# Splitting weights into float16 parts: two operations at the end of 20 items, or one inside each of 40, and a new order where two layers meet

### Which function is being tuned?

```python
x = x + _L0_xattn_ref(ctx_1024, _layernorm(x), ...)   # 16 heads, softmax over 512 + 256 keys
x = x + _L0_ffn_ref(_layernorm(x), w_gate, w_in, w_out)
    # logits = x @ w_gate.T ; top 2 of 8 ; gates = softmax of the two
    # for e in range(8): y += gates[:, e] * ((x @ w_in[e].T) @ w_out[e].T)
x = x + _L1_xattn_ref(_layernorm(x), ctx_1024, ...)
x = x + _L1_ffn_ref(_layernorm(x), router_w, router_b, w1, b1, w2, b2, ln_w, ln_b)
    # logits = x @ router_w.T + router_b ; top 2 ; for e: y += cw * (gelu(x @ w1[e].T + b1[e]) @ w2[e].T + b2[e])
```

### What was edited?

The split of a weight becomes two steps, `weight_part(2i)` the cast and `weight_part(2i+1)` the subtraction. From item 15 on each item without a `pair_AB` holds one step, ahead of `maximum(n, 1)`: 40 steps in items 15 to 59. `w_in` comes first, then `w_out`, then `w1` and `w2`. The transposes of the parts follow one item behind the subtraction, and the loads of `w1`, `w2` and `b2d` move from items 48 to 50 to items 37 to 39. Behind the items, each project comes right after the attend and products that cover its wait, DVE adds an item before it makes the low part of the next, normalises the first half of the tokens before the last item is added, and PE transposes that half between two products. Two `context_T` move ahead of the routing. In the second mixture `router(1)` and `route(1)` move ahead of `down(0, 0, 0)` and of the second hidden half, and 18 of 32 filler transposes go.

```diff
--- before.py
+++ after.py
@@ -19,9 +19,8 @@
 ITEMS = HEADS * B
 PAIR_ITEMS = 2 * B
 E, FF = 8, 512
-W_OUT_ITEM = 40
-W_IN_ITEM = W_OUT_ITEM + 8
-W1_ITEM = W_IN_ITEM + 8
+PART_ITEM = 15
+PART_STEPS = 5 * E
 E_VECTOR = 5
 FT = FF // P
 LN_EPS = 1e-5
@@ -268,6 +270,8 @@
 
             return 6 if p == 1 else PAIR_ITEMS * (p - 1) + 4
 
+        free_items = [n for n in range(PART_ITEM, ITEMS) if n not in {pair_AB_item(p) for p in range(1, NPAIR)}]
+        part_steps = dict(zip(free_items, range(PART_STEPS)))
         pairs_T = {pair_T_item(p): p for p in range(1, NPAIR)}
         pairs_AB = {pair_AB_item(p): p for p in range(1, NPAIR)}
 
-                e = n - W_IN_ITEM
+                e = n - B - 4 * E - 1
                 if e in (0, 1):
                     load(sp, w1n[:, e, :, :], w1_v[:, e, :, :], w1_loaded[e])
                     load(sp, w2n[:, e, :], w2_v[:, e, :], w2_loaded[e])
-                if W_OUT_ITEM < n <= W_OUT_ITEM + E:
-                    w_out_T(n - W_OUT_ITEM - 1)
-                if W1_ITEM < n <= W1_ITEM + 4:
-                    expert_T(*divmod(n - W1_ITEM - 1, 2))
+                k = part_steps.get(n - 1, -1)
+                if 2 * E <= k < 4 * E and k % 2:
+                    w_out_T(k // 2 - E)
+                if k >= 4 * E and k % 2:
+                    expert_T(*divmod(k // 2 - 2 * E, 2))
                 if e == 2:
...
+
+            def x0_high(c):
+                act.wait_ge(normT_copied, c + 1)
+                nc.scalar.copy(xTh[:, 512 * c:512 * c + 512], xT[:, 512 * c:512 * c + 512]).then_inc(x0_high_ready, 1)
+
+            moe0_high(0)
+            norm_T(0, 0, bank(0))
+            x0_high(0)
+            moe0_high(1)
             act.wait_ge(setup1_made, 1)
             nc.scalar.copy(wgT[:, :, :], bank(6, 0, 2 * E).rearrange("p (a n) -> p a n", a=2)).then_inc(setup1_copied, 1)
-
-            for c in range(2):
-                norm_T(c, c, bank(c))
-                act.wait_ge(normT_copied, c + 1)
-                nc.scalar.copy(xTh[:, 512 * c:512 * c + 512], xT[:, 512 * c:512 * c + 512]).then_inc(x0_high_ready, 1)
+            context_T(0)
+            norm_T(1, 1, bank(1))
+            x0_high(1)
+            context_T(1)
             gate_tanh(0)
             act.wait_ge(gates_ready, 1)
...
             for t in range(6):
                 scale_experts(t)
-            context_T(0)
-            context_T(1)
             scale_experts(6)
...
-                hidden(e, s, 0, range(2))
-                if e == 1:
-                    gate_tanh(1)
-                hidden(e, s, 0, range(2, FT))
+                hidden(e, s, 0)
                 if e == 0:
                     norm_T(3, 1, bank(7))
                     x_high(1)
+                    gate_tanh(1)
-            def parts(src, high, low, s):
-
-                link(nc.vector.tensor_copy(high, src))
-                nc.vector.tensor_tensor(low, src, high, ALU.subtract).then_inc(s, 1)
+            def weight_part(k):
+
...
+                if k % 2:
+                    dve.wait_ge(w_part_high_ready, k // 2 + 1)
+                    nc.vector.tensor_tensor(low, src, high, ALU.subtract).then_inc(s, 1)
+                else:
+                    nc.vector.tensor_copy(high, src).then_inc(w_part_high_ready, 1)
@@ -870,6 +900,8 @@
                     queries_low(n + 1)
                 if n in pairs_AB:
                     pair_AB_low(pairs_AB[n])
+                if n in part_steps:
+                    weight_part(part_steps[n])
                 maximum(n, 1)
@@ -882,23 +914,6 @@
                     attended_low(n - LAG)
                 if n > LAG:
                     accumulate(n - LAG - 1)
-                if W_OUT_ITEM <= n < W_IN_ITEM:
-                    e = n - W_OUT_ITEM
...
-                    parts(w_out_sb[:, e, :], w_out_part(e, 0), w_out_part(e, 1), w_out_parts_ready)
-                if W_IN_ITEM <= n < W1_ITEM:
...
-            for n in range(ITEMS - 4, ITEMS):
-                if n + 1 < ITEMS:
-                    attended_low(n + 1)
-                accumulate(n)
-                tile_pair_stats(n)
-                if n == ITEMS - 3:
-                    half_variances(0, LN_EPS, norm_var_ready)
-            half_variances(1, LN_EPS, norm_var_ready)
+            n = ITEMS - 4
+            accumulate(n)
+            attended_low(n + 1)
+            tile_pair_stats(n)
+            accumulate(n + 1)
+            tile_pair_stats(n + 1)
+            half_variances(0, LN_EPS, norm_var_ready)
+            attended_low(n + 2)
+            accumulate(n + 2)
+            tile_pair_stats(n + 2)
             dve.wait_ge(moe0_made, 2)
-            for c in range(2):
-                dve.wait_ge(norm_rstd_ready, c + 1)
-                normalise(c, x_cur, norm_ready)
+            dve.wait_ge(norm_rstd_ready, 1)
+            normalise(0, x_cur, norm_ready)
+            attended_low(n + 3)
+            accumulate(n + 3)
+            tile_pair_stats(n + 3)
+            half_variances(1, LN_EPS, norm_var_ready)
+            moe0_low(0)
+            x0_low(0)
+            dve.wait_ge(norm_rstd_ready, 2)
+            normalise(1, x_cur, norm_ready)
+            moe0_low(1)
+            x0_low(1)
@@ -961,14 +996,6 @@
                 nc.vector.tensor_tensor(gates[:, :, :], hit[:, 0, :, :], hit[:, 1, :, :], ALU.add).then_inc(gates_ready, 1)
                 dve.wait_ge(gates_ready, k + 1)
 
-            for c in range(2):
-                dve.wait_ge(moe0_high_ready, c + 1)
-                nc.vector.tensor_tensor(moe0l[:, 4 * c:4 * c + 4, :], bank(2 + c).rearrange("p (e n) -> p e n", e=4),
...
@@ -1130,13 +1157,12 @@
                 low_hidden(e, 0, static, range(0 if e else 2, FT, 2))
                 if static and s == 0:
                     x_low(1)
+                    route(1, bank(7, 0, NT * E).rearrange("p (t e) -> p t e", t=NT))
                 else:
                     add_expert(e - 1, 1, static)
                 if static and s == 1:
                     add_b2(0)
                 low_hidden(e, 1, static)
-                if static and s == 0:
-                    route(1, bank(7, 0, NT * E).rearrange("p (t e) -> p t e", t=NT))
                 if static and s == 1:
                     add_b2(1)
                 add_expert(e, 0, static and s == 0)
@@ -1356,46 +1410,26 @@
             for n in range(ITEMS - 3, ITEMS):
                 for half in range(2):
                     attend(n, half)
+                e = 2 * (n - ITEMS + 3)
                 if n == ITEMS - 3:
-                    w_in_out(0)
-                project(n - 1)
-                if n < ITEMS - 1:
-                    w_in_out(2 * (n - ITEMS + 3) + 1)
-                    w_in_out(2 * (n - ITEMS + 3) + 2)
-            w_in_out(5)
-            project(ITEMS - 1)
-            for e in range(6, E):
+                    project(n - 1)
                 w_in_out(e)
-
...
-            norm_T(4, 0, bank(0))
+                if n == ITEMS - 1:
+                    norm_T(4, 0, bank(0))
+                w_in_out(e + 1)
+                project(n)
+            w_in_out(6)
+            w_in_out(7)
+            setup1()
+            context_T(0)
+            context_T(1)
             norm_T(8, 1, bank(1))
             pe.wait_ge(setup1_copied, 4)
             router(0, bank(6))
             pe.wait_ge(moe0_low_ready, 2)
             pe.wait_ge(x0_low_ready, 2)
             pe.wait_ge(head_added, 2 * ITEMS)
+            pe.wait_ge(setup1_copied, 6)
-            for b in range(B):
-                if b >= 2:
-                    pe.wait_ge(setup1_copied, b + 3)
-                for i in range(CT):
-                    last = transpose(bank(4 + b % 2, i * P, (i + 1) * P), ctx_sb[:, b, i, :])
-                last.then_inc(setup1_made, 1)
+            for b in range(2, B):
+                context_T(b)
             norms_T1(0)
                 if first:
-                    pe.wait_ge(gelu_ready, 8)
-                    keep_clock(16, 6)
                     pe.wait_ge(gates_ready, 2)
                     pe.wait_ge(b2_loaded, 16 * NT)
                     transpose(ps[0:NT * E, 7, 0:P], gates[:, :, :].rearrange("p t e -> p (t e)")).then_inc(gatesT_made, 1)
@@ -1563,12 +1591,12 @@
@@ -1563,12 +1591,12 @@
                 up(0, 0, 0)
                 keep_clock(8, 4)
                 norm_T(16, 1, bank(7))
-                keep_clock(8, 4)
+                keep_clock(6, 4)
+                pe.wait_ge(normT_copied, 4)
+                router(1, bank(7))
                 down(0, 0, 0, True)
                 pe.wait_ge(x1_low_ready, 2)
                 up(0, 0, 1)
-                pe.wait_ge(normT_copied, 4)
-                router(1, bank(7))
```

More of the change, by code:

```diff
@@ L371, in _ @@
                         load(sp, b2d[t * E:(t + 1) * E, t, :], A["L1_ffn_b2"], b2_loaded)
+            if max(part_steps) == ITEMS - 1:
+                expert_T(1, 1)
             for e in range(E):
@@ L596, in _, with moe0_high @@
                 attended_high(n)
-            for c in range(2):
```

(51 more changed lines are left out.)

65 lines of the change are left out of this document (39 added, 26 removed).

### What did one profiled run look like?

How to read it: one execution, slowest core, us unless ns; L and a number is a source line. 1 busy time by engine, 2 the same in 40 slices (tenths; PEclk the granted TensorE clock), 3 DMA queues, 4 the chain that set the end, 5 groups by cost and what they waited for, 6 DMA issues and landing times. The chain is left out here.

```text
span 529.3 us, 11541 instructions
## 1 busy us (share of the span) xinstructions
PE 478.7 (90%) x4083; PEld 358.4 (68%) x4083; DVE 399.5 (75%) x1020; ACT 393.3 (74%) x768; POOL 273.0 (52%) x204
## 2 busy tenths in 40 slices
PE   6678989999999999999889988988979889999993
PEld 5346767777777777776656766776557765776763
DVE  5757666776776777787877877748987769899988
ACT  4898688998998998977777777833745566777772
POOL 4577566766776766775766666741640001142102
PEclk9789999999999999999999999999999999999998
DMA  7589899999997899979999869990000002333211
GB/s 206 132 146 186 162 245 177 202 192 171 203 206 170 198 195 176 184 166 172 173 222 193 156 148 166 217 225 1 1 1 2 1 1 58 90 95 88 54 22 41
DMA packets 252473, 72.06 MB, mean 136 GB/s; under 512 B 234256, under 2 KB 251008, under 8 KB 252416
## 3 DMA queue, kind: packets, MB, share of 16 engines
q1 hardware_dynamic: 250512, 70.67, 66.7%
q10 hardware_dynamic: 1904, 0.66, 0.5%
HBM read 12.58 MB, written 0.52 MB: 25 GB/s over the span
## 5 line engine op out<-in xcount | busy, mean ns | idle before, releaser
L408 POOL TENSOR_TENSOR phl<-probs,phl 128x768 f16<-128x768 f32 x128 | 218.6, 1708 | 105.6 <-ACT phl L544 105.6
L832 DVE TENSOR_REDUCE neg_max<-ps 128x1 f32<-128x768 f32 x128 | 121.7, 951 | 27.9 <-PE ps L1265 27.6
L536 ACT ACTIVATE probs<-ps,neg_max 128x768 f32<-128x768 f32 x128 | 115.7, 904 | 31.2 <-DVE neg_max L832 28.0
L1265 PE MATMUL ps<-kv,qkh 128*128 128x512 f16 (+1 forms) x512 | 106.0, 330 | 15.1 <-ACT probs L536 8.8
L544 ACT CAST phl<-probs 128x768 f16<-128x768 f32 x128 | 106.5, 832 | 7.0 <-DMA ptT<-phl 3.1
L1283 PE MATMUL ps<-ptT,kv 128*128 128x256 f16 x384 | 105.2, 274 | 3.2 <-ACT probs L536 1.7
L1285 PE MATMUL ps<-ptT,kv 128*128 128x256 f16 x384 | 105.1, 274 | 0.0
L1284 PE MATMUL ps<-ptT,kv 128*128 128x256 f16 x384 | 105.1, 274 | 0.0
L1265 PEld LDWEIGHTS ps<-kv,qkh 128*128 128x128 f16 x512 | 46.7, 99 | 38.3 <-issue 10.9
L1265 PE MATMUL ps<-kv,qkl 128*128 128x512 f16 (+1 forms) x256 | 63.2, 329 | 0.0
L837 DVE TENSOR_TENSOR yl<-ps,yh 128x256 f16<-128x256 f32 x64 | 27.1, 424 | 44.9 <-ACT yh L548 44.9
(11 more groups left out here) (199 smaller groups left out, 952.8 us busy)
## 6 DMA issues: line engine op xcount, KB each, us to landing
ptT<-phl SPq DMA_TRANSPOSE x128, 3.5
w_in_sb<-in_L_ffn_w_in SPq DMA_DIRECT2D x16, 128.0 KB, 2.8
mid<-in_L_ffn_w_out SPq DMA_DIRECT2D x16, 128.0 KB, 2.6
w1n<-in_L_ffn_w SPq DMA_DIRECT2D x8, 256.0 KB, 3.5
w2n<-in_L_ffn_w SPq DMA_DIRECT2D x8, 256.0 KB, 3.6
w<-in_L_xattn_Wkv SPq DMA_DIRECT2D x1, 896.0 KB, 6.0
ctx_sb<-in_ctx SPq DMA_DIRECT2D x3, 256.0 KB, 6.6
w<-in_L_xattn_Wq SPq DMA_DIRECT2D x1, 448.0 KB, 3.4
```

Of the source, the lines that this page charges most:

```text
L408: pool.tensor_tensor(lo, probs[:, j, :], hi, ALU.subtract).then_inc(probs_low_ready, 1)
L536: nc.scalar.activation(probs[:, j, :], S_PS[j][:, 0:NK], ACT.Exp, bias=neg_max[:, j:j + 1], accum_out=den[:, 2 * (n % 8) + j, :]).then_inc ...
L832: nc.vector.tensor_reduce(neg_max[:, j:j + 1], S_PS[j][:, 0:NK], op=ALU.max, axis=AX.X, negate=True).then_inc(max_ready, 1)
L1265: last = mm(S_PS[j][:, lo:hi], w[:, n % 2, q], keys[:, b, lo:hi], start=start, stop=w is qkl, skip_group_check=True)
```

### How fast was the old version?

| | us |
|---|---|
| median of 3 runs (lowest, highest) | 532.8 (532.5, 533.42) |
| the profiled execution | 531.17 |
| its span, first to last instruction | 529.3 |
| PE busy in the span | 478.7 (90%) |
| DVE busy | 399.5 (75%) |
| ACT busy | 393.3 (74%) |
| POOL busy | 273.0 (52%) |

### What was expected?

PE was taken to bound items 15 to 39 and DVE items 40 to 59. Loop -10.1, tail of the items -0.3 and second mixture -1.6 gave -12.0 from 532.8: 520.8 us, own range 518 to 524, over the cases 516.0 to 526.0.

### Did it help?

Run time went down by 1.6%.

The changed kernel takes 524.14 us (median of 4 executions, 523.81 to 525.19), the kernel before 532.65 beside it: a ratio of 0.9842, 95% interval 0.9824 to 0.9861, 8.5 us less. Forecast were 520.8 and 12.0 less. The time lies in the range over the cases (516.0 to 526.0) and 0.1 us above the forecast's own (518 to 524). The profiled execution took 524.0, its span 522.1 instead of 529.3, 7.2 less.

The account below looks back on a forecast made before the run.

Parts of the forecast that it names:

- range over the cases: Whole kernel: 516.0 to 526.0 us, taking in the free slot and leaving out the slower case.
- What bounds the kernel: Items 15 to 39: PE sets the pace, 4.58 us a plain item; items 40 to 59: DVE does, 5.58 an item.
- The port and the ring: Items with a step: POOL's subtraction blocks it, closing a dependency loop of 4.76 us (cast) or 5.03 (subtraction), mean 4.90.
- The items with a `pair_AB`: Five items between 15 and 59 that hold no step: 5.3 us each, bounds 5.05 and 5.6.
- The loop's sum: Items 15 to 59: 40 x 4.90 + 5 x 5.3 = 222.5 us against 232.56, so -10.1.
- What moves with the steps: Transposes of the parts and earlier weight loads in the items: priced at nothing, as some 14 us cover the transposes.
- Between items and first mixture: Behind the items: the last project's wait for DVE's addition goes; -0.3 us, bounds -0.8 and +0.7.
- Second mixture: Router earlier, gates made beside products, `down(0, 0, 1)` 2.8 us earlier, `gT` limiting: -1.6 us, bounds -2.8 and -0.5.
- The sum: Whole kernel: -10.1 - 0.3 - 1.6 = -12.0 us, against a median of 532.8.
- only the loop gains: Rival: the two new orders behind the loop bring nothing; 522.7 us, chance 0.09.
- The free slot: Rival, before the second maximum: neither step blocked, or only the cast, absorbed by PE's backlog; 516.6 us, chance 0.14.
- the port lost twice: Rival: POOL's next subtraction goes before DVE's waiting one, 1.64 us more; 537.2 with half, 553.6 with all, chance 0.10.

Follow-up runs that it names:

- e7: Changed kernel with the cast as a maximum over a length-one axis and the split's subtraction on POOL instead of DVE: 518.41 us.
- e4: Changed kernel with the split's cast made by a maximum over an axis of length one, still on DVE: 519.19 us.
- e9: e7 with the eight loads of `b2d` issued behind the 64 items instead of in item 39: 516.52 us.
- e3: Changed kernel with its one step per item behind the item's last addition, not ahead of the second maximum: 525.10 us.
- e6: Changed kernel with the addition to `x_cur` ahead of the attended values' low part, in the item before each `pair_AB` item: 521.77 us.
- e5: Changed kernel with 16 more filler transposes in PE's pause ahead of the second attention's first transposes: 524.66 us.
- e10: Changed kernel with e9's changes, e6's earlier addition and e5's 16 fillers together: 516.85 us.
- e12: e10 with ten of the 18 removed fillers back, in PE's pause ahead of `norm_T(16)` in the second mixture: 514.48 us.
- e8: e2 without the waits that each split's subtraction repeats after its cast: 531.86 us.
- e2: Changed kernel with both operations of a split back at the end of items 40 to 59, so the new orders alone: 543.80 us.

### Why was the prediction right or wrong?

**What bounds the kernel: right.** In e7 the items go back to PE's 4.58 as DVE's steps no longer meet POOL, and in e4 they come near it with every second step free.

**The port and the ring: right.** Steps take 1.35 and 1.61 us, each ending behind L415, and items 4.76 and 5.03. The 40 items with a step took 225.6 - 5 x 6.26 = 194.3, 4.86 each, where 4.90 was forecast, 1.7 us better. Most of that lies in item 15 and the items behind a `pair_AB`, which go at 4.58 with a cast (15, 29, 45) and at 4.76 with a subtraction (21, 37, 53). That blocking, and not DVE's time, is the price is shown by e4, where half the contacts went and 6.1 us of items 15 to 59 with them; in e9, which has none, they take 7.6 less. e3 shows the same ring at another place.

**The items with a `pair_AB`: the term that was mis-sized.** "I take 5.3 (bounds 5.05 and 5.6)"; measured 6.26, outside the bounds, 5 x 0.96 = 4.8 us. The two pieces of the earlier trace rows came from item 44, in the stretch where DVE set the pace: there PE began its pair products (241.06) while DVE still split a weight, ahead of item 44's first maximum (242.07 in the earlier trace rows), and the 3.09 us between the maxima holds only the rest of them. With no split at the items' end PE works through the whole item, as it did before in item 20, of which the trace of the kernel before shows the first maximum and the next item's (the last two lines):

```profile
241.06 0.46 PE L1224 MATMUL ps<-wqkvT 64*128 64x128 f32 x2 [0.90 <-DVE x_cur L851]
...
122.19 0.95 DVE L832 TENSOR_REDUCE neg_max<-ps 128x1 f32<-128x768 f32 x1
...
128.45 0.94 DVE L832 TENSOR_REDUCE neg_max<-ps 128x1 f32<-128x768 f32 x1
```

That is 6.26 us, at PE's pace, in the stretch without splits: it would have given the term. e6 shows that 0.33 of it is a wait. The loop's sum, -10.1, thus became -6.9. The forecast's split of that sum does not follow from its own terms: items 15 to 39 hold 22 steps and 3 `pair_AB`, 22 x 4.90 + 3 x 5.3 = 123.7 us and not "some 122", 2.7 slower than before and not "about 1". Measured is 125.4.

**What moves with the steps: near nothing here, but not by the reason given.** Item 42 lost 0.37 us to the loads of `b2d`, of which item 43 gave back 0.20; what covers the transposes is not the 14 us until PE reads them but the room in SP's queue, and at PE's own pace the same loads cost 3.6 us (e7 against e9).

**Between items and first mixture:** -0.59 for -0.3, within its bounds. The last project's wait is gone as forecast.

**A term that the sum did not have:** +1.34 between `logits` and the first `up`. Two `context_T` moved ahead of the routing and left PE without work for 2.10 us in the second attention; the low clock behind it cost 1.0 (e5). The other 0.3 goes with the earlier low stretch, under the routing, which lies 1.2 to 4.6 us behind the `logits`, before's 0.8 to 4.2. e10 and e12 have the same orders up to here, and neither has a fall behind the pause. e10's clock does not fall under the routing either, e12's does (first line e10, second e12):

```profile
356.00:357.00 1.00, 1.00 (x6) 0.48 (x5) 0.90 (x6) 0.00 (x0) 0.00 (x0) 1.00 0.00 0
356.00:357.00 1.00, 1.00 (x4) 0.30 (x2) 0.93 (x5) 0.45 (x2) 0.00 (x0) 0.50 0.00 0
```

e10 takes 55.87 us to the first `up`, as before (55.90), and e12 56.24; no run changes this alone. So by these traces the new orders cost nothing in this stage but for the clock. The prediction said where the moved products went and not what they had covered.

**Second mixture:** -1.76 for -1.6, and by the steps named: router, gates beside the products, `gT` as the limit. That three of the later traces (e8, e9, e10) lose nearly all of it or more to the clock was not foreseen either.

**The sum.** Of the 4.8 us between -12.0 and -7.2 in the profiled executions, 3.2 are the loop, 1.3 the clock, 0.7 the scatter ahead of item 15, less 0.45 that the tail and the second mixture brought more. The medians differ by 8.5 and not 7.2, since before's profiled execution was 1.5 us under its median and this one's 0.1. That is luck: with the 1.6 us that the forecast put between profile and median, the same trace would have meant 525.6, near the upper end of the range.

**The rivals.** Of the times named, "only the loop gains", 522.7, is the nearest, but not by its mechanism: the orders won 0.6 and 1.76 us in their stages, and the clock took 1.3 of it between them. The free slot and the port lost twice are ruled out by the steps of 1.35 and 1.61 us, each behind one L415.

### What carries over to other kernels?

An idle slot on DVE is worth its length only if no POOL operation that blocks it lies over it: put there an operation that is not held up, here the maximum over an axis of length one (0.68 us under L415 in e4), or let only every second item pay. Take the time of an item from a stretch with the bound that will hold after the change, not from one in which its work lay under the stall that is to go. When products move away, look at what they kept busy: a pause of 1.3 to 2.1 us on PE can be followed by microseconds at half clock; ten or sixteen fillers in it were cheaper here (e5, e12).

### What did the runs show that was not expected?

Two repeated waits ahead of an operation, 0.09 us between the starts of cast and subtraction (0.71 in e2, 0.62 in e8), cost 11 us through 7 items: POOL's subtraction then began first. The place of a low-clock stretch changes from trace to trace with the same orders, and decides whether it costs nothing (under the routing, in before), 0.3 (there, but later), 1.0, 1.6 or 3.3 us. Eight loads of 4 KB held SP's queue for 3.74 us in e7, longer than the two transposes in the next row, 3.00.
